# A decoder's middle stage as one program over eight groups, with new engine queues and one subtraction on GpSimd

**Profile.** How to read it: one execution, slowest core, us unless ns; L and a number is a source line. 1 busy time by engine, 2 the same in 40 slices (tenths; PEclk the granted TensorE clock), 3 DMA queues, 4 the chain that set the end, 5 groups by cost and what they waited for, 6 DMA issues and landing times. The chain is left out here.

```text
span 2712.3 us, 39874 instructions
## 1 busy us (share of the span) xinstructions
PE 2120.3 (78%) x15433; PEld 1299.7 (48%) x15433; DVE 1639.1 (60%) x3401; ACT 1115.4 (41%) x1915; POOL 675.8 (25%) x424
## 2 busy tenths in 40 slices
PE   2587877778889949797979788887879647788887
PEld 1465555655568834544444444444444434344443
DVE  3688787887535554646463646455554557666663
ACT  2477666776444413232323332332333223434432
POOL 1467554665200010313030303121221200000000
PEclk8677788877799969898989989898989868889999
DMA  2000000000050000000000000000000000000000
GB/s 67 5 4 7 7 7 5 4 7 7 1 137 7 1 1 0 1 0 1 1 1 1 1 1 1 1 1 1 1 1 1 5 4 5 15 9 8 8 4 8
DMA packets 40539, 23.64 MB, mean 9 GB/s; under 512 B 17648, under 2 KB 36896, under 8 KB 40352
## 3 DMA queue, kind: packets, MB, share of 16 engines
q1 hardware_dynamic: 40352, 21.10, 3.0%
HBM read 18.99 MB, written 2.10 MB: 8 GB/s over the span
## 5 line engine op out<-in xcount | busy, mean ns | idle before, releaser
L2297 POOL TENSOR_TENSOR arena<-arena,fw_g 128x1024 f32<-128x1024 f32 x32 | 75.4, 2355 | 612.8 <-DVE arena L2273 612.8
L2453 DVE TENSOR_TENSOR arena<-arena,lower_banks 128x512 f32<-128x512 f32 x128 | 86.8, 683 | 94.7 <-ACT arena L2444 94.7
L2117 PE MATMUL upper_banks<-arena,fw_A 64*64 64x64 f32 x2048 | 85.7, 253 | 73.8 <-DVE arena L2264 73.8
L1881 DVE TENSOR_TENSOR arena<-arena,lower_banks 128x512 f32<-128x512 f32 x96 | 66.1, 688 | 126.0 <-ACT arena L1869 122.0
L426 ACT ACTIVATE arena<-upper_banks 128x512 f32<-128x512 f32 x192 | 107.2, 592 | 81.2 <-PE upper_banks L397 51.6
L2444 ACT ACTIVATE arena<-lower_banks,moe_b 128x512 f32<-128x512 f32 x128 | 87.8, 687 | 121.5 <-PE lower_banks L2434 119.7
L539 POOL TENSOR_TENSOR score_mha<-score_mha,row_max_mha 128x1024 f32<-128x1024 f32 x64 | 121.4, 1902 | 56.0 <-DVE row_max_mha L477 56.0
L2434 PE MATMUL lower_banks<-c_xT,moe_w 128*128 128x512 f32 x256 | 128.3, 616 | 0.0
L397 PE MATMUL upper_banks<-ident,score_mha 128*128 128x128 f32 x512 | 107.7, 357 | 24.5 <-ACT score_mha L523 14.3
L2460 PE MATMUL upper_banks<-arena,moe_w 128*128 128x512 f32 x256 | 123.9, 598 | 3.7 <-DVE arena L2453 3.7
L2117 PEld LDWEIGHTS upper_banks<-arena,fw_A 64*64 64x64 f32 x2048 | 81.0, 166 | 95.2 <-issue 95.2
(11 more groups left out here) (451 smaller groups left out, 5496.6 us busy)
## 6 DMA issues: line engine op xcount, KB each, us to landing
ctx_cur<-in_ctx_dram SPq DMA_DIRECT2D x16, 256.0 KB, 3.4
moe_w<-in_L_ffn_W_dram SPq DMA_DIRECT2D x2, 1024.0 KB
out_dram<-arena SPq DMA_DIRECT2D x8, 256.0 KB, 2.3
arena<-in_mask_Bx1x1xS_ff_dram SPq DMA_DIRECT2D x16, 64.0 KB, 2.7
arena<-in_L_xattn_lstm_w_dram SPq DMA_DIRECT2D x1, 512.0 KB, 4.8
hid_w<-in_L_xattn_ffn_w_dram SPq DMA_DIRECT2D x2, 256.0 KB, 3.0
hid_w<-in_L_xattn_w_dram SPq DMA_DIRECT2D x2, 256.0 KB
fw_q<-in_L_attn_wq_dram SPq DMA_DIRECT2D x1, 512.0 KB
```

Source lines behind the costliest of these rows:

```text
L2117: mm = nc.tensor.matmul(pair[3][rows, h * TD:(h + 1) * TD], SA[rows, h, :], grad[rows, h * TD:(h + 1) * TD], start=False, stop=(b == 1 and ...
L2453: nc.vector.tensor_tensor(hid, hid, bank(ROW_BANK), ALU.mult).then_inc(S["moe1_scaled"], 1)
```

**Timings so far.**

| | us |
|---|---|
| median of 3 runs (lowest to highest) | 2712.02 (2706.32 to 2712.52) |
| profiled execution, its own time | 2713.97 |
| its span in the trace | 2712.3 |
| TensorE (PE) busy | 2120.3 (78%) |
| VectorE (DVE) busy | 1639.1 (60%) |
| ScalarE (ACT) busy | 1115.4 (41%) |
| GpSimd (POOL) busy | 675.8 (25%) |
| mean granted TensorE clock | 0.860 |

**Reference program.**

```python
def _L0_ffn_ref(hidden_states, w_red, wg, W1, b1, W2, b2):
    x = hidden_states.reshape(-1, c)
    x_red = x @ w_red
    wg_n = wg / jnp.maximum(jnp.linalg.norm(wg, axis=1, keepdims=True), 0.0001)
    gates = jax.nn.softmax(x_red @ wg_n.T, axis=1)
    scores, idx = jnp.max(gates, axis=1), jnp.argmax(gates, axis=1)
    h = gelu(W1[idx] of x + b1[idx])
    return (h @ W2[idx] + b2[idx]) * scores[:, None]

def step(carry, inp):                      # of _L1_attn_ref; one chunk of 64 tokens
    W, bb = carry
    xq_c, xk_c, xv_c = inp
    lr = jax.nn.sigmoid(jnp.einsum('bhkc,hcd->bhkd', xk_c, theta) + tb)
    eta = token_eta * (BASE_LR * lr / HD)
    Z1 = xk_c @ W + bb
    x_hat = (Z1 - mu) / std                # over the 64 features of a head
    y = g * x_hat + be
    gxh = (y - (xv_c - xk_c)) * g
    grad_x = (HD * gxh - gxh.sum(-1, keepdims=True) - x_hat * (gxh * x_hat).sum(-1, keepdims=True)) / (HD * std)
    dW = jnp.einsum('bhkc,bhkd->bhcd', eta * xk_c, grad_x)
    db = (eta * grad_x).sum(-2, keepdims=True)
    Zq = xq_c @ (W - dW) + (bb - db)
    return xq_c + g * ((Zq - mu2) / std2) + be

x = x + _L0_attn_ref(_layernorm(x, axis=-1), ...)
x = x + _L0_xattn_ref(_layernorm(x, axis=-1), ctx, ...)
x = x + _L0_ffn_ref(_layernorm(x, axis=-1), ...)        # middle stage
x = x + _L1_attn_ref(_layernorm(x, axis=-1), ...)       # middle stage
x = x + _L1_xattn_ref(_layernorm(x, axis=-1), ctx, ...)
x = x + _L1_ffn_ref(_layernorm(x, axis=-1), ...)
return x
```

**Modification.** The middle stage becomes one block without barriers between groups. Each operation is a small function of a group `k` (or `g`) that waits on semaphores counted over all groups. Four queues, one for each engine, run over `g` from -1 to 8 and hold work of three groups: the output product of group g - 1, the fast-weight part of g, and the choice and experts of g + 1. `units`, `sqrs`, `grads`, `SAs` and `smalls` exist twice and alternate by tile. The experts use banks 0 and 1 for their inputs, bank 2 for the weight rows and bank 3 for the sum, with two experts' hidden tiles in a ring instead of four. The subtraction of the part along the unit (`grad - sqr`) moves from VectorE to GpSimd (`grad_less_gpsimd`). The copies of the keys (`fw_kT`) move from VectorE to ScalarE. The idle products are gone, and some copies of x too. The functions of before for the fast-weight part are replaced whole.

```diff
-    def idle_products_tensor(b, count):
-        for n in range(count):
-            nc.tensor.matmul(bank(b), w["sel"][:, 0, :], w["fw_b_rows"][:, 0:512], start=True, stop=True)
...
-    def fast_tensor(pe, S, beside):
-        pe.wait_ge(S["ln4_T"], 1)
...
-    def fast_scalar(act, S, beside):
...
-    def fast_vector(dve, S, beside):
...
-    def fast_gpsimd(pool, S):
...
-    def middle_stage(S, group, following):
-        with nc.Block() as block:
...
+    def at(name, k, n=None):
+        return k * PER[name] + (PER[name] if n is None else n)
+    units = (unit, w["fw_b"][:, :])
+    sqrs = (sqr, w["fw_gbe"][:, :])
+    grads = (grad, w["fw_o"][:, :, :].rearrange("r p c -> r (p c)"))
+    SAs = (SA, m.sb("fw_A_2", [P, H, SEQ], m.stack_c))
+    dead_hidden = w["hid0_w2"][:, :, :].rearrange("k c n -> k (c n)")
+    smalls = (small[:, :, :], dead_hidden[:, 0:12 * H].rearrange("q (n h) -> q n h", n=12))
+    expert_hid = part(4096, 2 * EC * GN).rearrange("k (u c n) -> k u c n", u=2, c=EC)
+    expert_xT = w["hid0_w1"][:, :]
+    y_sb = red_sb = m.lstm_wh[:, :]
+    expert_cwT = z_sq[0:PART_ROWS, 0:GN]
+    expert_sum = z_sq[:, GN:2 * GN]
+    SUM_BANK, ROW_BANK, BACK_BANK, LN4_BANK, LR_BANK, Y_BACK_BANK, Y_BANK, CHOICE_BANK = 3, 2, 2, 1, 4, 5, 6, 7
+    HEAD_BANKS = (4, 5, 6)
...
+    def experts_added_vector(dve, S, k):
+        if not real(k):
+            return
+        dve.wait_ge(S["moe0_back"], at("moe0_back", k))
+        if k >= 1:
+            dve.wait_ge(S["x_kept"], at("x_kept", k - 1))
+        nc.vector.tensor_tensor(x_cur[:, :, :], x_next[:, :, :], in_tiles(bank(BACK_BANK)), ALU.add)\
+            .then_inc(S["moe0_added"], 1)
...
+    def keep_gpsimd(pool, S, k):
+        if real(k):
+            pool.wait_ge(S["moe0_added"], at("moe0_added", k))
+            nc.gpsimd.tensor_tensor(tiles_of(k), x_cur[:, :, :], bcast(w["fw_beo"][:, :], 1, GT), ALU.add)\
+                .then_inc(S["x_kept"], 1)
...
+    def y_first_tensor(pe, S, k):
+        if not real(k):
+            return
+        pe.wait_ge(S["fw_unit2"], at("fw_unit2", k))
+        nc.tensor.matmul(bank(Y_BANK), w["fw_qo"][:, :], xT[:, :], start=True, stop=False).then_inc(S["y_first"], 1)
...
+    def y_tensor(pe, S, k, pairs):
+        if not real(k):
+            return
+        pe.wait_ge(S["fw_turned_sb"], at("fw_turned_sb", k))
+        for p in pairs:
+            mm = nc.tensor.matmul(bank(Y_BANK), w["fw_go"][:, p, :], fw_qT[:, p, :], start=False, stop=(p == PAIRS - 1))
+        if pairs[-1] == PAIRS - 1:
+            mm.then_inc(S["fw_y"], 1)
...
+    def weight_rows_tensor(pe, S, k, e):
+        if not real(k):
+            return
+        pe.wait_ge(S["moe0_cwT"], at("moe0_cwT", k, 1))
+        if e >= 1:
+            pe.wait_ge(S["moe0_scaled"], at("moe0_scaled", k, EC * e))
+        elif k >= 1:
+            pe.wait_ge(S["fw_gxh"], at("fw_gxh", k - 1))
+        nc.tensor.matmul(bank(ROW_BANK), w["sel"][:, e, :], cwT_parts[:, :], start=True, stop=True)\
+            .then_inc(S["moe0_cw_rows"], 1)
...
+    def expert_input_tensor(pe, S, k, e, c):
+        if not real(k):
+            return
+        i = EC * e + c
+        if i >= 2:
+            pe.wait_ge(S["moe0_act"], at("moe0_act", k, i - 1))
+        else:
+            pe.wait_ge(S["ln3_T"], at("ln3_T", k))
+            if k >= 1:
+                pe.wait_ge(S["fw_unit"], at("fw_unit", k - 1))
+        nc.tensor.matmul(bank(i % 2), w["moe0_w1"][:, e, c * P:(c + 1) * P], expert_xT, start=True, stop=True)\
+            .then_inc(S["moe0_pre"], 1)
...
+    def expert_output_tensor(pe, S, k, e, c):
+        if not real(k):
+            return
+        i = EC * e + c
+        pe.wait_ge(S["moe0_scaled"], at("moe0_scaled", k, i + 1))
+        nc.tensor.matmul(bank(SUM_BANK), w["moe0_w2"][:, i, :], expert_hid[:, e % 2, c, :],
+                         start=False, stop=(i == E * EC - 1)).then_inc(S["moe0_used"], 1)
...
+    def head_tensor(pe, S, k, j):
+        if not real(k):
+            return
+        if j == 0:
+            pe.wait_ge(S["fw_lr_in"], at("fw_lr_in", k))
+        elif j == 1 and k >= 1:
+            pe.wait_ge(S["fw_x"], at("fw_x", k - 1))
+        elif j == 2 and k >= 1:
+            pe.wait_ge(S["fw_yT"], at("fw_yT", k - 1))
+        elif j >= 3:
+            pe.wait_ge(S["fw_heads_sb"], at("fw_heads_sb", k, j - 2))
+        nc.tensor.matmul(bank(HEAD_BANKS[j % 3]), w["fw_q" if j % 2 == 0 else "fw_k"][:, j // 2 * P:(j // 2 + 1) * P],
+                         xT[:, :], start=True, stop=True).then_inc(S["fw_heads"], 1)
...
+    def head_scalar(act, S, k, j):
+        if real(k):
+            act.wait_ge(S["fw_heads"], at("fw_heads", k, j + 1))
+            nc.scalar.activation((fw_qT if j % 2 == 0 else fw_kT)[:, j // 2, :], bank(HEAD_BANKS[j % 3]), ACT.Copy)\
+                .then_inc(S["fw_heads_sb"], 1)
...
+    def z_tensor(pe, S, k, t):
+        if not real(k):
+            return
+        if t == 0:
+            pe.wait_ge(S["ln4_T"], at("ln4_T", k))
+        else:
+            pe.wait_ge(S["fw_unit"], at("fw_unit", k, t))
+        with_row(pair[0], xT[:, t * P:(t + 1) * P], w["fw_z"], w["fw_b_rows"], True).then_inc(S["fw_z"], 1)
...
+    def z_unit_vector(dve, S, k, t):
+        if not real(k):
+            return
+        dve.wait_ge(S["fw1_rstd"], at("fw1_rstd", k, t + 1))
+        if t >= 2:
+            dve.wait_ge(S["fw_u"], at("fw_u", k, t - 1))
+        nc.vector.tensor_tensor(by_head(units[t % 2]), by_head(pair[0]), bcast(smalls[t % 2][:, 2, :], 2, TD), ALU.mult)\
+            .then_inc(S["fw_unit"], 1)
...
+    def grad_vector(dve, S, k, t):
+        if not real(k):
+            return
+        dve.wait_ge(S["fw_t"], at("fw_t", k, t + 1))
+        dve.wait_ge(S["fw_gx"], at("fw_gx", k, t + 1))
+        if t >= 2:
+            dve.wait_ge(S["fw_zq"], at("fw_zq", k, t - 1))
+        nc.vector.tensor_tensor(grads[t % 2], sqrs[t % 2], pair[1][:, :], ALU.add).then_inc(S["fw_gxh"], 1)
...
+    def grad_less_mean_vector(dve, S, k, t):
+        if real(k):
+            dve.wait_ge(S["fw_means"], at("fw_means", k, t + 1))
+            dve.wait_ge(S["fw_p"], at("fw_p", k, t + 1))
+            nc.vector.tensor_tensor(by_head(grads[t % 2]), by_head(grads[t % 2]), bcast(smalls[t % 2][:, 6, :], 2, TD),
+                                    ALU.subtract).then_inc(S["fw_less_mean"], 1)
...
+    def grad_along_gpsimd(pool, S, k, t):
+        if real(k):
+            pool.wait_ge(S["fw_means"], at("fw_means", k, t + 1))
+            nc.gpsimd.tensor_tensor(by_head(sqrs[t % 2]), by_head(units[t % 2]), bcast(smalls[t % 2][:, 7, :], 2, TD),
+                                    ALU.mult).then_inc(S["fw_u"], 1)
...
+    def grad_less_gpsimd(pool, S, k, t):
+        if real(k):
+            pool.wait_ge(S["fw_less_mean"], at("fw_less_mean", k, t + 1))
+            pool.wait_ge(S["fw_u"], at("fw_u", k, t + 1))
+            nc.gpsimd.tensor_tensor(grads[t % 2], grads[t % 2], sqrs[t % 2], ALU.subtract).then_inc(S["fw_less"], 1)
...
+    def step_vector(dve, S, k, t):
+        if real(k):
+            dve.wait_ge(S["fw_less"], at("fw_less", k, t + 1))
+            dve.wait_ge(S["fw_coef"], at("fw_coef", k, t + 1))
+            nc.vector.tensor_tensor(by_head(grads[t % 2]), by_head(grads[t % 2]), bcast(smalls[t % 2][:, 8, :], 2, TD),
+                                    ALU.mult).then_inc(S["fw_step"], 1)
...
+    def key_query_scalar(act, S, k, t):
+        if not real(k):
+            return
+        act.wait_ge(S["fw_kq"], at("fw_kq", k, t + 1))
+        if t >= 2:
+            act.wait_ge(S["fw_zq"], at("fw_zq", k, t - 1))
+        nc.scalar.activation(SAs[t % 2][:, :, :].rearrange("k (p two) q -> k two p q", two=2),
+                             pair[2].rearrange("k (two p q) -> k two p q", two=2, p=PAIRS), ACT.Identity,
+                             bias=m.one[:, 0:1]).then_inc(S["fw_A"], 1)
...
+    def zq_step_tensor(pe, S, k, t):
+        if not real(k):
+            return
+        pe.wait_ge(S["fw_A"], at("fw_A", k, t + 1))
+        pe.wait_ge(S["fw_step"], at("fw_step", k, t + 1))
+        for h in range(H):
+            for b in range(2):
+                rows = slice(b * SEQ, (b + 1) * SEQ)
+                mm = nc.tensor.matmul(pair[3][rows, h * TD:(h + 1) * TD], SAs[t % 2][rows, h, :],
+                                      grads[t % 2][rows, h * TD:(h + 1) * TD], start=False,
+                                      stop=(b == 1 and h in (H // 2 - 1, H - 1)), skip_group_check=True)
+        mm.then_inc(S["fw_zq"], 1)
...
             @block.tensor
             def _(pe):
+                for g in range(-1, GROUPS + 1):
+                    y_first_tensor(pe, S, g - 1)
+                    sum_back_tensor(pe, S, g)
+                    y_tensor(pe, S, g - 1, (0, 1, 2))
+                    y_tensor(pe, S, g - 1, (3, 4, 5))
+                    turn_of(pe, S, "ln4", g, LN4_BANK)
+                    y_tensor(pe, S, g - 1, (6, 7))
+                    z_tensor(pe, S, g, 0)
```

(177 more changed lines are left out.)

655 lines of the change are left out of this document (448 added, 207 removed).

**After the run.**

| | before | after |
|---|---|---|
| median | 2710.99 us (2706.32 to 2712.52, 4 runs) | 2497.82 us (2496.8 to 2500.24, 4 runs) |
| span of the profiled execution | 2712.3 | 2496.8 |
| mean granted TensorE clock | 0.860 | 0.873 |
| one group to the next | 143.8 | 114.8 |

A forecast was written before the change was run, and what follows sets the result against it. TensorE sets the middle stage's pace: 119.5 us busy less 8.0 idle products, less 2 for clock, plus 8 of waits is 117.5 us a group; seven periods save 184 us, the ends some 16, giving 2512 us, range 2470 to 2575.

The forecast's parts named there:

- The main cause: Fast-weight part: two tiles run side by side, where one chain left TensorE idle 23 us of 103.8; 8 us of waits left a group.
- the gap of the norm: Between groups: the next group's choice and the last group's output product go into TensorE's gaps; no size of its own.
- the idle products as a saving: Middle stage: removing 34 idle products a group takes 8.0 us off TensorE's busy time, 119.5 to 111.5 us.
- its way to a slower kernel: Fixed queues stop overlap; four subtractions cost 4.7 us and experts 8 a group, against 8 saved: about 2750 us, chance 0.02.
- The clock and the waits: TensorE in each group: 2 us less for a clock nearer 1.0, plus 8 us of waits left.
- The experts' narrow banks: Experts: one bank for weight rows and two for inputs instead of three and four, waits of 1 to 3 us a group.
- The subtraction on GpSimd: Fast-weight part: 1.22 us on VectorE becomes an estimated 2.4 on GpSimd; small, as no engine passes TensorE over a group.
- The barriers: Group ends: barrier removed; with copies and idle products around the first and last group, some 16 us more saved.

**Why the prediction was right.**

**The forecast and the time.** 2512 us was forecast in a range of 2470 to 2575; 2497.8 us was measured, 213 us less than before. One group takes 114.8 us where 117.5 was forecast and 143.8 was before: seven periods saved 203 us instead of 184, and what lies outside them 10 instead of 16.

**The main cause.** Before, the fast-weight part ran one tile's chain after the other. Now two tiles run side by side in the queues of all four engines, so that TensorE waits less for the ends of each tile's chain. This is worth 21.5 of the 29.0 us that a group became shorter: with the queues of the new kernel put back to one tile after the other, its doubled buffers kept, it took 2666.0 us, 168 us more. Of these 21.5 us a group, 13.4 were waits of TensorE and 8.1 its products at a lower clock (0.89 instead of 0.97). The prediction named this cause. Its sum took the waits of a group from 24.3 to 8 us, and they fell to 10.3; it put only 2 us on the clock.

**Second cause: the gap of the norm.** While the experts' sum is turned back and normalised, TensorE has no work of its own group. The prediction said that the last group's output product goes into a gap, without a price of its own. With that product put back at its own group's end the new kernel took 2573.6 us, 76 us more, 11.0 us a group: 4.3 us of them waits through copy, turn, addition and norm, 3.2 the products behind these waits at the low clock, and 1.5 a wait among the experts. The remaining 2 us were not assigned.

**The step that failed: the idle products as a saving.** The prediction took the 8.0 us of products that nobody reads out of TensorE's time as work, and its way to a slower kernel counted them as 8 us saved. As a count of busy time this is right. As a saving it is not: the kernel before without these products, and with nothing else changed, took 2738.1 us, 25 us more than with them. TensorE then waited 6.3 us more in a group, and its real products took 4.5 us more, with the clock of a group at 0.87 instead of 0.92; that is 2.8 us more than the 8.0 that were gone. So the products stood where TensorE mostly had to wait, and they held the clock. In the new kernel the last group's output product stands in the place of 19 of the 34, and taken out of it, it leaves 4.3 us of waits and a low clock there again. The new kernel was not run with idle products, so what it would gain or lose by them is not shown.

**The clock and the waits, mis-sized.** The sum took 2 us off for the clock and kept 8 of waits. TensorE's busy time in a group fell from 119.5 to 104.5 us: 8.0 by the idle products and 6.9 more, where 2 were forecast. That the 6.9 are mostly the clock (0.97 instead of 0.92) is an estimate from the kernel with one tile after the other, which has the same products as the new one and needs 112.6 us for them at 0.89. The waits left are 10.3 us instead of 8. The two misses, 5.0 us one way and 2.3 the other, leave the 2.7 us between 117.5 and 114.8: that the period came out so near is in part luck.

**The experts' narrow banks.** 1 to 3 us of waits a group were expected. There were none in the read group: all its 10.3 us of waits are for the fast-weight part and a norm, and in the last 24 us of the experts TensorE was busy throughout, at full clock.

**The subtraction on GpSimd.** It was priced at 2.4 us instead of 1.22, and called small since no engine passes TensorE over a whole group. The price is right: 2.36 us alone, a median of 2.76 for the second tile of a pair. But over the loop of the tiles VectorE is busy 36.75 us of 42 and TensorE 36.00. With the subtraction back on VectorE the new kernel took 2526.2 us, 28 us more, so the move is about an eighth of the gain and was overlooked. That it helps by unloading the fullest queue fits the traces and is not separated from the two engines' hold-ups. With one tile after the other it is the reverse: there the kernel took 2647.8 us with the subtraction on VectorE and 2666.0 with it on GpSimd, 14 to 18 us more.

**The barriers.** The prediction gave them no price by themselves. With nine barriers put back between the rounds the new kernel took 2514.1 us, 16 us more, 1.8 each (1.6 by the period of 116.4 us). They do not clear the semaphores, as those of before do, and stand in the order of the new kernel; in before TensorE waited 2.2 us at a group's head, and 4.9 without the idle products.

**Does it add up?** For one group: 114.8 us after, + 21.5 (one tile after the other), + 11.0 (output product), + 1.6 (barrier, by its own period of 116.4), - 1.6 (subtraction back on VectorE in that order, 136.3 to 134.7), - 2.8 (idle products back) is 144.5 us, against 143.8 before. This is a sum of single steps, the last of them taken on the kernel before; they were not run together, so that it comes within 1 us is no proof that they add. The doubled buffers, the key copies on ScalarE and the experts' banks were not tried alone.

**What to carry to other kernels.**

Read the share of each engine in the stretch where the path runs, not over the stage: here VectorE's queue was as full as TensorE's in the loop (36.75 and 36.00 us of 42), and which engine an operation belongs on turned with the order of the tiles. Do not count products that nobody reads as time to be saved before you know what TensorE would wait for in their place: here 8.0 us a group of them, taken out, made the group 2.8 us longer. Work of a neighbouring group in the gap of a norm paid twice, 4.3 us of waits and 3.2 us by the clock of what follows.

**What the runs showed of the hardware.**

VectorE and GpSimd hold each other up in operations with two inputs from SBUF. These are lines of the trace of after: the multiply of 128 x 16 elements for the first and second tile of a pair, and GpSimd's subtraction for both (shortest, median, longest duration in ns):

```profile
L2521 DVE TENSOR_TENSOR fw_small<-fw_eta,fw_small x16: 163/164/165, 1060.5 to 1893.7; 128x16 f32<-128x16 f32 x16
L2521 DVE TENSOR_TENSOR hid_w<-fw_eta,hid_w x16: 619/1866/1925, 1075.4 to 1906.8; 128x16 f32<-128x16 f32 x16
```

```profile
L2540 POOL TENSOR_TENSOR arena<-arena x16: 2349/2356/2363, 1082.2 to 1908.6; 128x1024 f32<-128x1024 f32 x16
L2540 POOL TENSOR_TENSOR fw_o<-fw_o,fw_gbe x16: 2354/2758/3153, 1087.8 to 1919.0; 128x1024 f32<-128x1024 f32 x16
```

The same small multiply takes 164 ns alone and up to 1.93 us when GpSimd is in the midst of a tensor operation. The scaling of a norm (128 x 128, one tensor from SBUF) can be held as well. The two norms of a group in after, four scalings each (busy us, mean ns of one):

```profile
L2139 DVE TENSOR_SCALAR x_norm<-ctx_cur,ln_moments,ln_rstd 128x128 f32<-128x128 f32 x28 | 22.0, 845 | 0.0
...
L2139 DVE TENSOR_SCALAR x_norm<-x_cur,ln_moments,ln_rstd 128x128 f32<-128x128 f32 x32 | 8.9, 342 | 4.8 <-ACT ln_rstd L2129 4.8
```

The second line's norm has no GpSimd operation beside it in the read group, and its scalings take 342 ns. Those of the first line have nearly the same median, 340 ns, but the longest takes 2.37 us: single ones are held, and these raise the mean to 845. In the read group the four together take 3.14 us from 1295.32 us on, and GpSimd begins this operation behind the begin of the first:

```profile
1295.48 2.38 POOL L2500 TENSOR_TENSOR arena<-arena 128x1024 f32<-128x1024 f32 x1 [1.40 <-DVE arena L2490]
```

The reductions were not held: these two lines of after overlap, and the reduction keeps its 1.22 us; the 16 of this kind take 1.20 to 1.22 us.

```profile
1313.31 1.22 DVE L2505 TENSOR_REDUCE hid_w<-fw_gbe 128x16 f32<-128x1024 f32 x1 [1.21 <-POOL fw_gbe L2500]
```

```profile
1313.23 2.36 POOL L2540 TENSOR_TENSOR arena<-arena 128x1024 f32<-128x1024 f32 x1
```

The Trainium skill, page "GPSIMD Engine Reference", section "1. Specifications", names the SBUF interfaces as shared with VectorE, with contention for VectorE instructions that have two SBUF inputs or run in a 2-port mode; by that rule, the trace agrees for the first kind, with 0.164 against 1.87 us in the median, and no run here shows in which mode the scaling ran.

A barrier over all engines cost 1.8 us here (16 us for nine), at a place where TensorE ends the round and the others have little to do.
